# The q norm as the exponential's scale per row, in a kernel of a state space layer and windowed attention

### What does this kernel compute?

```python
xn = layernorm(x)                                  # x: 4096 tokens x 256
return x + mamba(xn) + attention_layers(xn)        # attention on 2 x 2048 tokens

# mamba: 512 inner channels, 16 states, per token
h = exp(dt * A) * h + dt * x_conv * B;  y = sum(h * C)
# attention: each of 2 layers, 8 heads of 64, windows of 128
q, k, v = split(shift_token(x) @ wqkv)
q = l2norm(q) * q_scale;  k = l2norm(k) * k_scale  # l2norm(t) = t / |t|, per token and head
q, k = rotary_xpos(q, k)
sim = 8.0 * q @ k.T                                # over own and previous window
attn = softmax(where(mask, -big, sim))             # per row (token and head)
x = x + (attn @ v) @ wo
x = x + gated_feed_forward(layernorm(shift_token(x)))
```

### What does the change do?

ScalarE no longer multiplies q by its `rnorm`: `turn` on ScalarE is left for k alone, and TensorE transposes q as the transfer leaves it. The scores are then those of the unscaled q, and the exponential takes `rnorm` of its row and head as its scale. As its bias it takes `shifts`, which a new VectorE stage `mr(a, c)` forms as the product of `nmax` and `rnorm` for four heads at a time, two such products in an attention step. `rnorm` gets a third part, so that q's norms are kept in two slots in turn. GpSimd's `turn` for q now waits for the exponentials that last read its slot, instead of for ScalarE's scaling. The orders of all engines, for the first, the steady and the last pass, are new lists.

```diff
-    rnorm = sb("rnorm", [P, 2 * HEADS])
+    rnorm = sb("rnorm", [P, 3 * HEADS])
+    shifts = sb("shifts", [P, HEADS])
-    normed = Signal("normed", 2 * HEADS * NA)
+    normed = Signal("normed", HEADS * NA)
+    shifts_ready = Signal("shifts_ready", 2 * NA)
 # VectorE
+            def scale_max(a, c):
+                dve.wait_ge(*nmax_ready.at(it, a * PAIRS + 2 * c + 2))
+                dve.wait_ge(*rnorm_ready.at(it, 2 * a + 1))
+                dve.wait_ge(*probs_ready.at(it, (a - 1) * HEADS + 4 * c + 4))
+                part = slice(4 * c, 4 * c + 4)
+                slot = a % 2 * HEADS + 4 * c
+                dve.tensor_tensor(shifts[:, part].rearrange("p (o h) -> p o h", o=2),
+                                  nmax[:, part].rearrange("p (o h) -> p o h", o=2),
+                                  rnorm[:, slot:slot + 4].rearrange("p (h o) -> p o h", o=2), ALU.mult).then_inc(shifts_ready.sem, 1)
 # ScalarE
-            def norm_heads(name, a):
-                i = "qk".index(name)
+            def norm_heads(a):
+                i = 1
...
                 for h in range(HEADS):
                     act.activation(rot[:, i, h * DH:(h + 1) * DH], rot[:, i, h * DH:(h + 1) * DH], ACT.Copy,
-                                   scale=rnorm[:, i * HEADS + h:i * HEADS + h + 1]).then_inc(normed.sem, 1)
+                                   scale=rnorm[:, 2 * HEADS + h:2 * HEADS + h + 1]).then_inc(normed.sem, 1)
...
             def exps(a, g):
-                act.wait_ge(*nmax_ready.at(it, a * PAIRS + 2 * c + 2))
+                act.wait_ge(*shifts_ready.at(it, 2 * a + c + 1))
...
                     act.activation(probs[:, g, odd, :], bank(it, ("s", a, p))[:, hh * 256:(hh + 1) * 256], ACT.Exp,
-                                   bias=nmax[:, 2 * p + hh:2 * p + hh + 1], accum_out=rowsum[:, head:head + 1])\
+                                   bias=shifts[:, 2 * p + hh:2 * p + hh + 1],
+                                   scale=rnorm[:, a % 2 * HEADS + head:a % 2 * HEADS + head + 1], accum_out=rowsum[:, head:head + 1])\
 # GpSimd, scale_heads
-                pool.wait_ge(*normed.at(it, HEADS * (n - 1)))
+                if i:
+                    pool.wait_ge(*normed.at(it, HEADS * a))
+                else:
+                    pool.wait_ge(*probs_ready.at(it, HEADS * (a - 1)))
+                slot = 2 if i else a % 2
 # TensorE, heads
-                    pe.wait_ge(*normed.at(it, HEADS * (2 * a + i + 1)))
+                    if i:
+                        pe.wait_ge(*normed.at(it, HEADS * (a + 1)))
+                    else:
+                        pe.wait_ge(*rot_added[0].at(it, D16 * (a + 1)))
 # one part of VectorE's order of the steady passes
-+scan +scan +scan o(6) w2(2) m(7,0) m(7,1) +turn(q,0) m(7,2) m(7,3) +turn(k,0) rinv(7) +scan +scan o(7)
++scan +scan w2(2) +scan o(6) m(7,0) m(7,1) mr(7,0) m(7,2) m(7,3) +turn(q,0) mr(7,1) +turn(k,0) +scan rinv(7)
```

More of the change, by code:

```diff
@@ L73 @@
 PE_ORDER = """
[L74 to L78, removed]
@@ L84 @@
[L84 to L87, removed]
+o(6,3) heads(7) +q(0) s(7,0) s(7,1) +k(0) wo(6) pT(7,0) pT(7,1) pT(7,2) pT(7,3) o(7,0) o(7,1) o(7,2) rb(7)
+o(7,3) wo(7) sh(3) +v(0) +heads(0) +q(1) +s(0,0) hT(3) +s(0,1) +k(1) h(3,0) h(3,1) h(3,2) h(3,3) out(0)
@@ new lines @@
+h(3,4) h(3,5) +dt(1) +pT(0,0) +pT(0,1) w2(3) +o(0,0) +o(0,1) out(1) +pT(0,2) +pT(0,3) +rb(0) +heads(1) +q(2)
++z(0) +z(1) +o(0,2) +o(0,3) +k(2) +z(2) +v(1) +s(1,0) +s(1,1) +z(3) +wo(0) +pT(1,0) +pT(1,1) +pT(1,2)
++pT(1,3) +o(1,0) +o(1,1) +v(2) +rb(1) +o(1,2) +o(1,3) +heads(2) +q(3) +s(2,0) +wo(1) +s(2,1) +sh(0) +pT(2,0)
++k(3) +pT(2,1) +pT(2,2) +pT(2,3) +v(3) +hT(0) +o(2,0) +o(2,1) +h(0,0) +h(0,1) +h(0,2) +o(2,2) +o(2,3)
++h(0,3) +h(0,4) +h(0,5) +heads(3) +rb(2) +s(3,0) ++xnT(0) +s(3,1) +w2(0) ++xnT(1) +pT(3,0) +pT(3,1) ++in(0)
@@ new lines @@
++pT(3,2) +pT(3,3) +x2T(0) +o(3,0) +o(3,1) +rb(3) +o(3,2) +o(3,3) +q(4) +k(4) ++in(1) +wo(2) ++in(2) +wo(3)
+++in(3) +sh(1) ++conv(0) ++conv(1) +heads(4) +q(5) +hT(1) +k(5) +h(1,0) +h(1,1) +h(1,2) +h(1,3) +h(1,4)
++s(4,0) +h(1,5) +s(4,1) +v(4) +w2(1) +heads(5) ++xdbl +x2T(1) +pT(4,0) +pT(4,1) ++dt(0) +s(5,0) +s(5,1)
++o(4,0) +o(4,1) +q(6) +k(6) +pT(4,2) +pT(4,3) +rb(4) +o(4,2) +o(4,3) +v(5) +pT(5,0) +rb(5) +pT(5,1) +pT(5,2)
++pT(5,3) +o(5,0) +o(5,1) +wo(4) +o(5,2) +o(5,3) +wo(5) +v(6) +sh(2) +heads(6) +q(7) +s(6,0) +k(7) +hT(2)
@@ L88 @@
++s(6,1) +h(2,0) +h(2,1) +h(2,2) +h(2,3) +h(2,4) +pT(6,0) +h(2,5) +pT(6,1) +pT(6,2) +pT(6,3) +v(7) +o(6,0)
++o(6,1) +w2(2) +rb(6) +o(6,2)
 """
 DVE_ORDER = """
[L90 to L93 removed]
@@ L94 @@
[L94 to L98, removed]
@@ new lines @@
++mr(0,1) gate(1) +scan +scan +turn(k,1) h(3,0) h(3,1) branch(0) h(3,2) h(3,3) +scan h(3,4) h(3,5) +scan
++scan +scan w2(3) +u(1) +scan +rinv(0) branch(1) +scan +scan +scan +scan +turn(q,2) +turn(k,2) +o(0) +m(1,0)
++m(1,1) +mr(1,0) +m(1,2) +m(1,3) +mr(1,1) +scan ++norm(0) +wo(0) +rinv(1) +scan +scan +scan +o(1) ++norm(1)
++turn(q,3) +m(2,0) +m(2,1) +wo(1) +mr(2,0) +m(2,2) +m(2,3) +stats(0) +mr(2,1) +scan +scan +turn(k,3) +scan
++scan +h(0,0) +h(0,1) +scan +scan +h(0,2) +scan +rinv(2) +h(0,3) +scan +h(0,4) +h(0,5) +m(3,0) +m(3,1) +scan
@@ new lines @@
++mr(3,0) +scan +m(3,2) +m(3,3) +o(2) +mr(3,1) +w2(0) +scan +rinv(3) +scan +scan +scan +turn(q,4) +turn(k,4)
++o(3) +wo(2) +scan +wo(3) +scan +stats(1) +scan +scan +scan +scan +turn(q,5) +turn(k,5) +scan +scan +h(1,0)
++scan +h(1,1) +h(1,2) +m(4,0) +h(1,3) +h(1,4) +m(4,1) +m(4,2) +m(4,3) +h(1,5) +mr(4,0) +mr(4,1) +scan +scan
++scan +w2(1) +scan +scan +m(5,0) +m(5,1) +m(5,2) +rinv(4) +m(5,3) +mr(5,0) +mr(5,1) +scan +scan +turn(q,6)
++turn(k,6) +o(4) +rinv(5) +scan +scan +scan +wo(4) +o(5) +scan +wo(5) +scan +stats(2) ++u(0) +turn(q,7)
@@ L103 @@
++m(6,0) +m(6,1) +mr(6,0) +turn(k,7) +m(6,2) +m(6,3) +mr(6,1) +scan +scan +scan +h(2,0) +h(2,1) +rinv(6)
++h(2,2) +h(2,3) +h(2,4) +h(2,5) +scan +gate(0) +scan
 """
 ACT_ORDER = """
-+dA v(7) heads(7) +dA +q(0) e(7,0) e(7,1) +k(0) pT(7,0) e(7,2) e(7,3) pT(7,1) rb(7) pT(7,2) pT(7,3) +dA +dA
-+dA +v(0) +turn(q,0) +turn(k,0) +heads(0) hn(3) +q(1) hT(3) +e(0,0) +e(0,1) +dA +dA +dA +e(0,2) +e(0,3)
-h(3,0) h(3,1) +dt(2) +k(1) +dt(3) +dA +dA h(3,2) h(3,3) h(3,4) h(3,5) +dA +dA +turn(q,1) +dA +dA last(3)
@@ L108 @@
[L108 to L121, removed]
+heads(7) v(7) +q(0) +dA +dA e(7,0) e(7,1) +k(0) e(7,2) e(7,3) pT(7,0) pT(7,1) pT(7,2) pT(7,3) +dA +dA rb(7)
++turn(k,0) +dA +heads(0) hn(3) +v(0) +q(1) hT(3) +e(0,0) +dA +e(0,1) +dA +dA +dA +e(0,2) +e(0,3) h(3,0)
@@ new lines @@
++k(1) h(3,1) h(3,2) h(3,3) h(3,4) h(3,5) +dA +pT(0,0) +pT(0,1) +dA +dA last(3) +dt(2) +dt(3) +dA +dA
++turn(k,1) +dA +pT(0,2) +rb(0) +start(0) +dA +dA +pT(0,3) +heads(1) +q(2) +z(0) +start(1) +k(2) +z(1) +z(2)
++dA +v(1) +dA +dA +e(1,0) +e(1,1) +e(1,2) +e(1,3) +dA +pT(1,0) +pT(1,1) +z(3) +pT(1,2) +pT(1,3) +turn(k,2)
++rb(1) +v(2) +heads(2) +q(3) +dA +dA ++xn(0) +e(2,0) +e(2,1) +e(2,2) +pT(2,0) +e(2,3) +k(3) +hn(0) +dA
++pT(2,1) +hT(0) +last(0) +dA +dA +dA +h(0,0) +h(0,1) +pT(2,2) +pT(2,3) +h(0,2) +dA +v(3) +dA +h(0,3)
@@ new lines @@
++turn(k,3) +h(0,4) +h(0,5) +heads(3) +rb(2) +dA +dA ++xn(1) +skip(1) ++xnT(0) +dA +e(3,0) +e(3,1) ++xnT(1)
++e(3,2) +e(3,3) +dA +pT(3,0) +pT(3,1) +dA +dA +pT(3,2) +pT(3,3) +x2T(0) +rb(3) ++in(0) +q(4) +k(4) ++in(1)
++dA +dA +dA ++in(2) ++in(3) +dA +dA +dA +turn(k,4) +hn(1) ++silu(0) ++silu(1) +q(5) +hT(1) +k(5) +dA
++heads(4) +dA +dA +h(1,0) +h(1,1) +h(1,2) +last(1) +h(1,3) +h(1,4) +h(1,5) +dA +dA +e(4,0) +e(4,1) +dA +dA
++turn(k,5) +e(4,2) +e(4,3) +heads(5) +v(4) ++xdbl +dA +dA +pT(4,0) +x2T(1) +pT(4,1) ++dt(0) ++dt(1) +dA
@@ L122 @@
++e(5,0) +e(5,1) +q(6) +e(5,2) +k(6) +pT(4,2) +pT(4,3) +e(5,3) +rb(4) +dA +dA +dA +v(5) +pT(5,0) +pT(5,1)
++pT(5,2) +rb(5) +pT(5,3) +dA +dA +dA +dA +turn(k,6) +heads(6) +v(6) +q(7) +hn(2) +k(7) +hT(2) +e(6,0)
++e(6,1) +e(6,2) +e(6,3) +dA +dA +dA +last(2) ++skip(0) +h(2,0) +h(2,1) +h(2,2) +h(2,3) +h(2,4) +h(2,5)
++pT(6,0) +pT(6,1) +dA +pT(6,2) +pT(6,3) ++dA ++dA +turn(k,7) +rb(6)
 """
 POOL_ORDER = """
-add(30) scan +scan add(31) +turn(q,0) +rot(q,0) +rot(k,0) +add(0) merge(1) +turn(k,0) +q(1) +add(1) +scan
@@ L130 @@
[L130 to L133, removed]
+add(30) scan add(31) +scan +turn(q,0) +rot(q,0) +rot(k,0) merge(1) +add(0) +turn(k,0) +scan +add(1) stats(3)
++q(1) +skip(0) +scan +scan +add(2) +add(3) +rot(q,1) +rot(k,1) +scan +turn(q,1) +turn(k,1) +q(2) +add(4)
@@ new lines @@
++scan +scan +add(5) +add(6) +scan +scan ++halo +add(7) +add(8) +rot(q,2) +rot(k,2) +scan +turn(q,2)
++turn(k,2) +q(3) +add(9) +add(10) ++norm(0) ++norm(1) +scan +rot(q,3) +stats(0) +add(11) +scan +rot(k,3)
++turn(q,3) +q(4) +scan +scan +add(12) +turn(k,3) +scan +add(13) +add(14) +scan +carry +scan +scan +add(15)
++add(16) +add(17) +turn(q,4) +rot(q,4) +rot(k,4) +turn(k,4) +scan +skip(1) +stats(1) +scan +add(18) +scan
++q(5) +add(19) +rot(q,5) +rot(k,5) +scan +add(20) +add(21) +scan +turn(q,5) +turn(k,5) +add(22) +scan
@@ L139 @@
-+v(5) +y(0) +v(6) +bc(15) ++bc(0) +k(7) +v(7) ++v(0) ++k(0)
```

(80 more changed lines are left out.)

162 lines of the change are left out of this document (69 added, 93 removed).

### What did one profiled run look like?

How to read it: one execution, slowest core, us unless ns; L and a number is a source line. 1 busy time by engine, 2 the same in 40 slices (tenths; PEclk the granted TensorE clock), 3 DMA queues, 4 the chain that set the end, 5 groups by cost and what they waited for, 6 DMA issues and landing times. The chain is left out here.

```text
span 2176.2 us, 39560 instructions
## 1 busy us (share of the span) xinstructions
PE 1946.1 (89%) x11840; PEld 1318.8 (61%) x11840; DVE 1905.0 (88%) x2598; ACT 1648.1 (76%) x4031; POOL 1044.2 (48%) x1214
## 2 busy tenths in 40 slices
...
GB/s 184 171 207 200 185 206 225 180 174 228 197 220 184 198 228 202 170 209 237 184 210 156 207 226 195 229 177 179 213 218 231 172 181 213 195 201 180 224 166 54
DMA packets 131842, 425.22 MB, mean 195 GB/s; under 512 B 13584, under 2 KB 34832, under 8 KB 113072
## 3 DMA queue, kind: packets, MB, share of 16 engines
...
## 5 line engine op out<-in xcount | busy, mean ns | idle before, releaser
L762 DVE TENSOR_TENSOR_SCAN hb<-dA,state,hb 128x512 f32<-128x512 f32 x512 | 659.3, 1288 | 31.1 <-ACT dA L956 15.0
L1178 POOL DMA_DIRECT2D ysum<-dA x256 | 220.0, 873 | 394.7 <-DVE dA L769 295.2
L755 DVE TENSOR_TENSOR hb<-u_sb,bc 128x1024 f32<-128x1024 f32 x256 | 324.1, 1266 | 68.3 <-DMA bc<-bc_rows 62.0
L956 ACT ACTIVATE dA<-dt_sb,par 128x512 f32<-128x512 f32 x512 | 348.1, 726 | 33.9 <-DMA ysum<-dA 32.7
L1162 POOL COPY state<-hb 128x2 f32<-128x2 f32 x256 | 200.2, 784 | 334.2 <-DVE hb L762 333.6
L769 DVE TENSOR_TENSOR dA<-hb,bc 128x1024 f32<-128x1024 f32 x256 | 313.4, 1224 | 0.0
L1487 PE MATMUL ring<-hT,w 128*128 128x256 f32 x1280 | 299.4, 389 | 8.4 <-ACT hT L1104 8.4
L1058 ACT ACTIVATE rot<-rot,rnorm 128x64 f32<-128x64 f32 x1024 | 255.1, 336 | 54.4 <-DMA rot<-sq 39.2
L1487 PEld LDWEIGHTS ring<-hT,w 128*128 128x128 f32 x1280 | 243.4, 194 | 59.2 <-ACT hT L1104 20.7
L1083 ACT ACTIVATE probs<-ring,nmax 128x256 f32<-128x256 f32 x512 | 235.5, 479 | 54.3 <-DVE nmax L841 53.9
L1247 POOL TENSOR_TENSOR rnorm<-rnorm,powers 128x8 f32<-128x8 f32 x128 | 244.3, 1908 | 23.5 <-POOL rnorm L1244 21.1
...
## 6 DMA issues: line engine op xcount, KB each, us to landing
bc<-bc_rows SPq DMA_DIRECT2D x128, 1024.0 KB, 6.2
ysum<-dA POOLq DMA_DIRECT2D x256, 512.0 KB, 7.1
rot<-sq POOLq DMA_DIRECT2D x128, 256.0 KB, 4.7
...
```

The source lines that it names most:

```text
L755: dve.tensor_tensor(hb[:, slot:slot + 2, :], u_pair, bc[:, g % 2, :, 0, :], ALU.mult)\
L762: dve.tensor_tensor_scan(hb[:, k % H_RING, :], dA[:, k % DA_RING, :], hb[:, k % H_RING, :], state[:, k:k + 1], ALU.mult, ALU.add).then_inc ...
L956: act.activation(dA[:, k % DA_RING, :], dt_sb[:, j, :], ACT.Exp, scale=par[:, C_ALOG + n:C_ALOG + n + 1]).then_inc(dA_ready.sem, 1)
L1178: pool.dma_start(ysum[j, :, :], dA[:, out:out + 2, :].rearrange("p n t -> p (n t)"), accum_op=ALU.bypass if first else ALU.add).then_inc(a ...
```

### How long did it take before?

| | before |
|---|---|
| time, median of 3 runs | 2177.48 us (2172.27 to 2177.95) |
| profiled execution, its time | 2178.02 us |
| its span | 2176.2 us |
| PE busy | 1946.1 us, 89% |
| DVE busy | 1905.0 us, 88% |
| ACT busy | 1648.1 us, 76% |
| POOL busy | 1044.2 us, 48% |
| mean granted TensorE clock | 0.962 of full |

### What was predicted before the run?

The prediction took the chain through VectorE and TensorE as the bound; 41 us of shorter waits less 25 us of new products gave 16 us faster, 2161 us, 8 times in 10 between 2120 and 2195 us.

### Did it help?

Faster: a run takes 2.9% less time than it did.

The kernel after took 2111.4 us (median of 4 runs, 2107.79 to 2117.57), beside 2175.73 us for the kernel before. The ratio is 0.9709, with a 95% interval of 0.9679 to 0.9738: about 63 us less. The profiled execution took 2117.57 us, with a span of 2115.8 us and a mean granted TensorE clock of 0.973 of full.

A forecast was written before the change was run, and what follows sets the result against it.

The forecast's parts named there:

- the new orders can move as much either way, since they reshuffle every engine: All engines' new lists: could shift the time as much as the 16 us sum, faster or slower; this set the range's width.
- about 41 less 25, 16 us faster: Whole kernel: at most 41 us of VectorE and TensorE waits saved, less 25 us of added VectorE products.
- Half of the 1024 scale operations: ScalarE: 512 scalings at 0.249 us each go, 128 us, counting only as far as others wait for ScalarE.
- Only about half of the 29.9 us can go: TensorE's wait for the scaled heads: k's scaling stays and k is transposed first; 10 us was counted as saved.
- About half of the 62 us: VectorE's waits for ScalarE (squares 33.6, decays 15.0, gelu 13.4 us): a shorter ScalarE queue saves 31 us.
- 128 products: VectorE, between row maximum and exponentials: new 128x4 products, about 25 us added, judged from a 196 ns reciprocal.
- The other side: VectorE: its ScalarE waits give way to other waits and the products add 25 us whole, 2202 us; slower had chance 0.27.

The follow-up runs named there:

- two moves in the transfer queue's list: Kernel before with the sixth `bc` load ahead of the next chunk's tokens and `w2`, and `xres`, `w1`, `wo` loads ahead of the fourteenth `bc` load: 2103.23 us.

### Why was the prediction wrong?

The size was wrong: 2161 us was forecast, in a range of 2120 to 2195 us, and the kernel took 2111.4 us, a ratio of 0.9709 to before. The direction was right by luck, as it was forecast from work taken off ScalarE, and the change without its new lists made the kernel slower (2193.23 us).

**The main cause of the outcome is that VectorE no longer waits for the loads of `bc`, the rows of B and C that the scan multiplies with; that comes from the new lists, and not from the q norm.** In the kernel before, two moves in the transfer queue's list were enough for a gain of this size. Before, VectorE stood still for 62.0 us for these loads: 38.4 us for one load of a chunk that was issued behind the next chunk's tokens, and 21.0 us for another that was issued in time and landed late behind about 3 MB of other loads. In the kernel after the wait was 2.5 us, and VectorE's whole idle time fell by 61.7 us (271.2 to 209.5 us). With these two moves, and the kernel otherwise as before, it took 2103.23 us (ratio 0.9663). With the new lists and the old code it took 2125.06 us (0.9761). With the first of these loads moved back behind the tokens and weights, the kernel after rose to 2136.58 us (0.9812), and the wait to 34.3 us. What in the new lists ended the wait for the other load, which still lands late (9.1 to 11.5 us after its issue), was not tried, so that of the 63 us only the first place is shown by itself, with 22 to 25 us.

The step that failed is "the new orders can move as much either way, since they reshuffle every engine". The orders were taken for chance, and only widened the range. But the longest wait of VectorE, the full engine, was for these loads, it was the first row of the view that the prediction took its waits from, and the new list of the transfer queue has the first of these loads ahead of the tokens. The sum put this wait at nothing; it took only the waits for ScalarE (62 us, by coincidence the same size), and of those only 2.6 us went.

The sum of the change itself, "about 41 less 25, 16 us faster", was not what the change does either:

| lists of stages | code before | code after | the change |
|---|---|---|---|
| those of before | 2179.47 us | 2193.23 us (1.0055) | +12 us |
| of before, two moves in the transfer queue's list | 2103.23 us (0.9663) | 2127.54 us (0.9773) | +24 us |
| those of after | 2125.06 us (0.9761) | 2111.4 us (0.9709) | -11 us |

The numbers in brackets are ratios to the kernel before from the same series of runs, and the last column is worked out from them, each to within 5 to 10 us by their intervals. Whether the change pays hangs on the lists around it, as far as places in them were tried:

- "Half of the 1024 scale operations", 128 us of ScalarE: right, 126.1 us went. But the prediction left out that an exponential with a scale per row takes longer, 566 ns against 479, which gave back 46.7 us. Leaving the scale out took the kernel after from 2111.4 to 2094.61 us, so in the new lists this missing term alone is worth about 17 us.
- "Only about half of the 29.9 us can go" at the scaled heads: about right where the lists stayed, 18.6 us were left. "About half of the 62 us" of VectorE's waits for ScalarE: with the old lists these were 26.0, 15.9 and 11.1 us, 53 us in all, so 9 us went instead of 31.
- 128 products, "about 25 us": they took 19.8 us, a little less. Placed behind the row maximum, they and the longer exponential raised TensorE's wait for the exponentials from 28.6 to 49.6 us in the old lists (which of the two did more was not tried). That the product stands in this chain was said; that TensorE would pay for it was not in the sum.
- The other side, the products on top whole, 25 us more and 2202 us: the change alone cost about 12 us, and 24 us where the two moves had taken the wait for `bc` away. VectorE's busy time rose by 24.1 us there (1905.3 to 1929.4 us). So in the old lists this side was nearer to what the change does than the sum was.

What stays open: the two moves of loads brought about 73 us and removed only 56 us of waiting for `bc`. VectorE's busy time stayed (1905.0 and 1905.3 us) and its idle time fell by 75.8 us; 9.0 us of the rest is its wait for the scores (34.3 to 25.3 us). TensorE's wait for `rinv` (42.3 to 5.4 us), its busy time (1946.1 to 1915.0 us) and its granted clock (0.962 to 0.981) moved with it, but which of these follows from which was not tried. Nor was it tried how much the places chosen for the products in the old lists cost, or the place chosen for q's scaling in the new ones.
